# Expert-tile stages of a four-layer network: TensorE's read of two weight homes moved behind the gate and up products, and each reader loads only the plan fields that it uses

## Chip, cores and metric

One Trainium2 chip (trn2), one core. The metric is the device time of one execution in microseconds (us), the median of several runs; lower is better.

## What is computed

The reference chains four layers on x of shape (4, 512, 512), 2048 tokens of 512 channels. Each layer adds to x what a feed-forward part makes of a decayed mix of x. Layers 0, 1 and 3 are mixtures of experts, layer 2 is a dense 8-bit one. The part of layer 1, cut to what matters:

```python
selected = top_k(softmax(x @ gate_w), 8)            # 64 experts
# tokens sorted by expert, in bfloat16
g = ragged_dot(sorted_inputs, gate, group_sizes)     # 512 -> 192
u = ragged_dot(sorted_inputs, up, group_sizes)
expert_out = ragged_dot(silu(g) * u, down, group_sizes)   # 192 -> 512
out = einsum('tke,tk->te', unsorted, routing_weights)
```

Layer 0 has 16 experts (4 for each token) and a shared one, 512 -> 384 -> 512 in float32. Layer 3 has 64 experts with 64 places each, 512 -> 192 -> 512 in float32.

## The kernel before

The program is a row of stages with a barrier of all engines between them (`Stage.__exit__`, L38). The stages that matter here are the three calls of `tiles_stage`: `tiles0`, `tiles1` and `tiles3`, for layers 0, 1 and 3. An earlier stage has sorted the tokens by expert into rows in HBM; `tiles_stage` takes them tile by tile (128 rows in layers 0 and 1, 64 rows in layer 3): 97 tiles in layer 0, 192 in layer 1, 64 in layer 3.

For a tile t TensorE (PE) does four things: `turn_x` turns the tile's 128x512 input by four transposes (L1440), `gate_up` makes the gate and up products (L1452), `turn_mid` turns their gated product (L1461), and `down` makes the down product (L1470). ScalarE (ACT) copies the turned inputs and makes the exponential, VectorE (DVE) and GpSimd (POOL) finish the gate in layer 1, DVE copies the result, and a DMA stores it.

SyncE (SP) issues the loads. In its step for tile n it issues the rows of tile n+1 (`rows`, L1352), then the gate and up weights of tile n (L1364), then the down weights of tile n-2 (L1374). Weights live in a ring of four homes. A tile of the same expert as the last one needs no new weights: the DMA has a condition `cond=fresh` and moves nothing where that is zero. So both SP and PE must know at run time which expert and which home a tile has. The routing stage writes this into a small table in SBUF, `plan`, one row of four int32 fields for each tile: EXPERT, HOME, OLD_HOME (the home of an earlier tile, LAG rows back) and FRESH. In layers 0 and 1 an engine reads a row with `Planned.read` (L411), which is one TENSOR_LOAD instruction of its sequencer into four registers. SP reads twice in each step (for tile n and for tile n-2), PE once (the homes for gate_up of tile n and for down of tile n-3). Layer 3 has one tile for each expert and no plan.

Each engine's order is written out by hand in a function `step`, and `ring_steps` runs it: eight tiles are unrolled, then a loop of four steps a turn, and the rest is unrolled again; layer 0 has longer turns of twelve steps with other work beside. Before the change PE's step n is: read the plan row, turn_x(n+1), gate_up(n), turn_mid(n-2), down(n-3).

Of the kernel before, what the change touches and what calls it, by code (L numbers as in the profile page):

```python
# [6 lines left out]
ALU = mybir.AluOpType  # L7
# [12 lines left out]
class Stage:  # L20
# [5 lines left out]
    def __init__(self, nc, name):  # L26
        self.nc, self.name, self.stack = nc, name, ExitStack()
        self.sems, self.waited = [], None
# [34 lines left out]
def after(eng, sem, value):  # L63

    if not isinstance(value, int) or value > 0:
        eng.wait_ge(sem, value)  # L66
# [314 lines left out]
class Route:  # L381
# [2 lines left out]

    def __init__(self, routed, total, top, tile, capacity=None, seq_major=False):
        self.routed, self.total, self.top, self.tile, self.capacity, self.seq_major = routed, total, top, tile, capacity, seq_major
        self.picks = top + total - routed
        self.tiles = total if capacity else TOKENS * self.picks // tile + total  # L390
        self.slots = self.tiles * tile
        self.rows = self.slots + (tile if capacity else 0)
        self.row = DIM + 1 + routed if capacity else DIM
# [2 lines left out]


RING = 4
LAG = 3
EXPERT, HOME, OLD_HOME, FRESH = range(4)  # L400


class Planned:


    def __init__(self, nc, plan, total):
        self.nc, self.plan, self.total = nc, plan, total

    def read(self, eng, n):
        row = self.plan[0:1, bass.ds(n, 1), :].rearrange("a n f -> a (n f)")  # L410
        return self.nc.values_load_multi_w_load_instructions(  # L411
            row, engines=[eng.engine], min_val=0, max_val=self.total - 1,
            skip_runtime_bounds_check_because="the routing stage writes every field of the row within its bound")[1]
# [2 lines left out]
        return self.nc.s_assert_within(value, 0, top, skip_runtime_bounds_check_because="the routing stage keeps it within")  # L416

    def load_of(self, eng, n):
        fields = self.read(eng, n)
        return self.within(fields[EXPERT], self.total - 1), self.within(fields[HOME], RING - 1), self.within(fields[FRESH], 1)  # L420

    def homes(self, eng, n):
        fields = self.read(eng, n)
        return self.within(fields[HOME], RING - 1), self.within(fields[OLD_HOME], RING - 1)


STEPS = P // BATCH
# [10 lines left out]
def route_stage(nc, name, r, hT, ident, ones, before, gw_dram, expert_dram, slot_of, weight_of, plan,  # L438
# [11 lines left out]
    with Stage(nc, name) as s:  # L450
# [3 lines left out]
        total, rec, run, gsum = s.sb("total", [P, GT]), s.sb("rec", [P, GT]), s.sb("run", [P, E]), s.sb("gsum", [P, E])  # L454
# [6 lines left out]
        fresh, order, zero_n = s.sb("fresh", [1, r.tiles]), s.sb("order", [1, r.tiles]), s.sb("zero_n", [1, r.tiles])  # L461
        order_i = s.sb("order_i", [1, r.tiles], INT32)
# [82 lines left out]
        def _(dve):  # L545
# [7 lines left out]
            with dve.Fori(0, BATCH) as g:  # L553
                n = 0
                tiles = bass.ds(g * GT, GT)
# [32 lines left out]
            def then(ins):  # L588
                nonlocal done
                done += 1  # L590
                ins.then_inc(finish, 1)
                dve.wait_ge(finish, done)
# [28 lines left out]
            for g in range(BATCH):  # L621
                tiles = slice(g * GT, (g + 1) * GT)
# [6 lines left out]
            n_t = r.tiles  # L629
            column = lambda c: plan[:, 0:n_t, c]  # L630
# [5 lines left out]
            then(dve.tensor_tensor_scan(order[:, :], fresh[:, :], zero_n[:, :], -1.0, ALU.add, ALU.add))  # L636
            dve.tensor_copy(column(FRESH), fresh[:, :])
            then(dve.tensor_copy(order_i[:, :], order[:, :]))
            dve.tensor_scalar(column(HOME), order_i[:, :], RING - 1, None, ALU.bitwise_and)
            then(dve.tensor_scalar(plan[:, LAG:n_t + LAG, OLD_HOME], order_i[:, :], RING - 1, None, ALU.bitwise_and))  # L640


def send_turns(eng, tile_work, side, side_turn, turns=None):
# [624 lines left out]
def ring_steps(eng, body, tiles, lag, beside=False):  # L1268

    def side_turn(turn):
        for k in range(Ratios.STEPS):
            body(Tile(Ratios.STEPS // RING * turn + k // RING, k % RING), turn, k)

    rounds, done = (tiles - 1) // RING, 2
    if beside:
        side_turn(0)  # L1280
        with eng.Fori(1, TILES // 2 - 1) as turn:
            side_turn(turn)
        side_turn(TILES // 2 - 1)
        done = TILES // 2 * Ratios.STEPS // RING
    else:
        for n in range(done * RING):
            body(Tile(n // RING, n % RING), None, None)
    if done < rounds:
        with eng.Fori(done, rounds) as q:  # L1289
            for j in range(RING):  # L1290
                body(Tile(q, j), None, None)
    for n in range(rounds * RING, tiles + lag):
        body(Tile(n // RING, n % RING), None, None)


def tiles_stage(nc, name, r, dtype, inner, ident, x_rows, y_rows, gu_dram, d_dram, planned=None,
                beside=None, sums=None):
# [8 lines left out]
    T, n_t = r.tile, r.tiles  # L1306
# [4 lines left out]
    with Stage(nc, name) as s:  # L1311
# [17 lines left out]
        side = beside(s) if beside else None  # L1329
# [103 lines left out]
        @block.tensor  # L1433
        def _(pe):
            def turn_x(t):

                s.apart(pe, x_kept, t.n)
                s.apart(pe, xg_in[t.j], 16 * (t.q + 1))
                for kt in range(CT):
                    last = pe.transpose(ps_x[:, kt, :], xg[t.j][:, kt * P:(kt + 1) * P], ident[0:T, 0:T])  # L1440
                last.then_inc(x_turned, 1)

            def gate_up(t, at):
                b = t.j % 2
                pe.wait_ge(x_kept, t.n + 1)
                pe.wait_ge(gu_in[t.j], 16 * (t.q + 1))

                after(pe, gu_kept if low else mid_done, t.n - 1)
                halves = ((ps_g, 0, 2 * inner),) if joined else ((ps_g, 0, inner), (ps_u, inner, 2 * inner))
                for ps, lo, hi in halves:  # L1450
                    for kt in range(CT):
                        last = pe.matmul(ps[b][:, 0:hi - lo], xgT[t.j][:, kt, :], home(wgu, at, kt)[:, lo:hi],  # L1452
                                         start=kt == 0, stop=kt == CT - 1)
                last.then_inc(gu_done, 1)

            def turn_mid(t):
                s.apart(pe, mid_done, t.n + 1)

                s.apart(pe, m_kept, t.n)
                for c in range(IC):  # L1460
                    last = pe.transpose(ps_m[:, c, :], mid[t.j][:, c * IP:(c + 1) * IP], ident[0:T, 0:T])  # L1461
                last.then_inc(m_turned, 1)

            def down(t, at):
                pe.wait_ge(m_kept, t.n + 1)
                pe.wait_ge(down_in[t.j], 16 * (t.q + 1))

                after(pe, y_kept, t.n - 1)
                for c in range(IC):
                    last = pe.matmul(ps_y[t.j % 2][:, :], midT[t.j][:, c, :], home(wd, at, c), start=c == 0, stop=c == IC - 1)  # L1470
                last.then_inc(y_done, 1)

            turn_x(Tile(0, 0))

            def step(t, turn, k):
                ahead, m, d = t.back(-1), t.back(2), t.back(LAG)
                at, d_at = planned.homes(pe, t.n) if planned else (t.j, d.j)
                if ahead.exists(n_t):
                    turn_x(ahead)
                if t.exists(n_t):  # L1480
                    gate_up(t, at)
                if m.exists(n_t):
                    turn_mid(m)
                if d.exists(n_t):
                    down(d, d_at)
            ring_steps(pe, step, n_t, 3, beside=side is not None)

        @block.scalar
        def _(act):
# [392 lines left out]
def program(nc, x, f, cond, mix_w, mix_u, l0_router, l0_gate_up, l0_gate_up_scales, l0_down, l0_down_scales,  # L1882
# [11 lines left out]
    with Stage(nc, "all") as a:  # L1894
# [25 lines left out]
        def sparse(s, layer, r, dtype, inner, router, gate_up, down, slot_of, weight_of, beside=None, beside_send=None):  # L1920

            ident_in = ident_bf if dtype == BF16 else ident
            x_rows, y_rows = (rows_of(layer, n, r, dtype) for n in ("x", "y"))

            step = P * ZEROS * 4 // (DIM * mybir.dt.size(dtype))
            fills = [x_rows[lo:min(lo + step, r.rows), :] for lo in range(0, r.rows, step)]
            plan = s.sb("plan", [1, r.tiles + LAG, 4], INT32)
            route_stage(nc, f"route{layer}", r, hT, ident, ones, before, router, expert_of_tile, slot_of, weight_of, plan, fills)
            send_stage(nc, f"send{layer}", r, dtype, hT, ident, slot_of, x_rows, beside_send)
            tiles_stage(nc, f"tiles{layer}", r, dtype, inner, ident_in, x_rows, y_rows, gate_up, down, Planned(nc, plan, r.total), beside)  # L1930
            return y_rows

        def places_of(s, r):
# [9 lines left out]
        with Stage(nc, "ffn0") as s:  # L1943
            slot_of, weight_of = places_of(s, r0)
            y_rows = sparse(s, 0, r0, FP32, 384, l0_router, l0_gu, l0_dn, slot_of, weight_of,
                            beside=lambda t: Ratios(t, hT, f, decay, bonus, factor, ratios))
# [9 lines left out]
        x_rows = rows_of(3, "x", r3, FP32)  # L1956
        with Stage(nc, "float8") as keep:
# [3 lines left out]
            with Stage(nc, "ffn1") as s:  # L1961
                y_rows = sparse(s, 1, r1, BF16, 192, l1_router, l1_gu, l1_dn, slot_of, weight_of,
                                beside_send=lambda t: weights(t, ident_bf))
# [82 lines left out]
```

## Time and profile before

| what | us |
|---|---|
| median of 3 runs | 3668.68 |
| lowest, highest | 3668.19, 3684.69 |
| the profiled execution, its own time | 3665.83 |
| its span in the profile | 3664.3 |
| tiles of layer 0, with the ratios beside | about 774 to 1614 |
| tiles of layer 1 | about 2106 to 2642 |
| tiles of layer 3 | about 3284 to 3664 |

A time of the profile is counted from the start of the span. "PE" is a matmul's row, "PEld" a weight load's, and a name with q ("SPq", "PEldq") is work of an engine's sequencer, during which the engine itself is idle. "issue" as a releaser means that the engine waited for nothing that the profile shows. A wait for several semaphores is put down to the one that came last by the profile; where the engine named had long been done, it was another, often a DMA.

### The profile page before, as it was taken

How to read it: one execution, taken by the hardware profiler on the slowest of the kernel's cores; microseconds unless marked ns; L12 is line 12 of the kernel's file. 1: busy time of each engine (PE TensorE's matmuls, PEld its weight loads, DVE VectorE, ACT ScalarE, POOL GpSimd, SP SyncE). 2: the span in 40 equal slices, each digit the busy share in tenths (PEclk: the TensorE clock that was granted, in tenths of full speed). 3: DMA queues.
4: the chain of work that ended last, by engine and by line, in shares of the span. 5: the costliest groups of instructions: out<-in, count | busy, mean ns of one | idle time of the engine just before them, and what ended most of it. 6: DMA issues, size and time to landing. Idle time of an engine off the chain costs nothing. (4 is left out here: it accounts for less than half of the span.)

```text
span 3664.3 us, 45318 instructions
## 1 busy us (share of the span) xinstructions
PE 1972.2 (54%) x8343; PEld 1059.3 (29%) x8360; DVE 2367.4 (65%) x3312; ACT 1063.4 (29%) x1935; POOL 1797.4 (49%) x1938
## 2 busy tenths in 40 slices
PE   0000004159999999951411077777635444439997
PEld 0000002135555555531201033333313222323332
DVE  5686885138888888856575367777767777731211
ACT  0001000024444444410111056666524443421111
POOL 0003551555555555547057356555567777532332
PEclk9999998579999999985655589999956666669998
DMA  8976778444344343226723265455273222119996
GB/s 212 201 173 127 149 149 300 179 169 145 120 151 137 135 157 115 81 93 177 322 101 116 80 192 175 162 159 183 93 193 99 80 56 57 29 46 259 278 263 182
DMA packets 229974, 558.53 MB, mean 152 GB/s; under 512 B 75261, under 2 KB 100478, under 8 KB 222596
## 3 DMA queue, kind: packets, MB, share of 16 engines
q1 hardware_dynamic: 144868, 317.70, 27.4%
q0 software_dynamic: 60976, 187.20, 17.6%
q10 hardware_dynamic: 24048, 52.70, 6.0%
q8 instruction: 31, 0.51, 0.1%
q14 instruction: 51, 0.42, 0.0%
HBM read 636.95 MB, written 289.52 MB: 253 GB/s over the span
## 5 line engine op out<-in xcount | busy, mean ns | idle before, releaser
L1452 PE MATMUL tiles_ps_g<-tiles_wgu,tiles_xgT 128*128 (+1 forms) x2056 | 621.6, 440 | 47.5 <-issue 22.3
L1470 PE MATMUL tiles_ps_y<-tiles_wd,tiles_midT 128*128 (+2 forms) x1222 | 512.4, 536 | 5.8
L1835 POOL TENSOR_TENSOR all_hT<-all_hT 128x512 f32<-128x512 f32 x192 | 327.8, 1717 | 77.9 <-DVE all_hT L1774 70.4
L1452 PEld LDWEIGHTS tiles_ps_g<-tiles_wgu,tiles_xgT 128*128 128x128 f32 (+2 forms) x2056 | 284.0, 145 | 250.0 <-issue 138.8
L1494 ACT ACTIVATE tiles_xgT<-tiles_ps_x 128x512 bf16<-128x512 bf16 (+2 forms) x353 | 196.9, 558 | 428.1 <-PE tiles_ps_x L1440 427.7
L1420 POOL DMA_DIRECT2D l_y_rows<-tiles_y x289 | 164.3, 568 | 315.0 <-DVE tiles_y L1558 295.4
L732 POOL DMA_INDIRECT l_x_rows<-send_rows,send_picked x208 | 213.0, 1024 | 139.4 <-DVE send_picked L700 76.3
L1452 PE MATMUL tiles_ps_u<-tiles_wgu,tiles_xgT 128*128 x776 | 266.1, 486 | 0.0
L1544 DVE RECIPROCAL tiles_den<-tiles_den 128x192 bf16<-128x192 bf16 x192 | 259.8, 1353 | 6.6
L1470 PEld LDWEIGHTS tiles_ps_y<-tiles_wd,tiles_midT 128*128 128x128 f32 (+2 forms) x1222 | 170.6, 151 | 169.8 <-issue 148.7
L1506 ACT ACTIVATE tiles_sil<-tiles_ps_g 128x384 f32<-128x384 f32 (+1 forms) x161 | 68.2, 424 | 509.4 <-PE tiles_ps_u L1452 341.3
L1405 POOL DMA_INDIRECT out_rows<-tiles_y,tiles_ids x64 | 91.2, 1425 | 252.8 <-DMA out_rows<-tiles_y,tiles_ids 196.4
L503 PE MATMUL route_ps_lgT<-all_hT,route_gw 128*16 (+3 forms) x64 | 37.2, 736 | 318.0 <-DMA route_gw<-in_l_router 318.0
L1388 POOL TENSOR_TENSOR tiles_sil<-tiles_den,tiles_gu 128x192 bf16<-128x192 bf16 x192 | 104.0, 542 | 200.8 <-DVE tiles_den L1544 196.7
L921 POOL DMA_INDIRECT l_x_rows<-chain_rows,chain_picks x128 | 149.2, 1165 | 78.2 <-issue 48.7
L1452 PEld LDWEIGHTS tiles_ps_u<-tiles_wgu,tiles_xgT 128*128 128x128 f32 x776 | 147.7, 190 | 102.5
L1758 DVE RECIPROCAL all_hT<-all_hT 128x512 f32<-128x512 f32 x48 | 160.9, 3353 | 7.4 <-DVE all_hT L1756 5.9
L1774 DVE TENSOR_TENSOR_SCAN all_hT<-all_hT,all_decay 128x511 f32<-128x511 f32 x96 | 164.2, 1711 | 0.0
L1547 DVE TENSOR_TENSOR tiles_mid<-tiles_sil,tiles_ps_g 64x192 f32<-64x192 f32 x64 | 22.1, 346 | 214.5 <-ACT tiles_sil L1506 214.5
L109 PE MATMUL factors_tf_ps<-factors_condT,all_ones 128*128 128x4 f32 x2 | 0.6, 366 | 284.1 <-DMA factors_condT<-in_cond 284.1
L184 POOL DMA_DIRECT2D l_gate_up_bf<-in_l_gate_up x16 | 9.0, 560 | 287.7 <-PEq L35 287.7
L1440 PE MATMUL tiles_ps_x<-all_ident_bf,tiles_xg 128*128 128x128 bf16 x768 | 78.6, 228 | 126.5 <-issue 82.2
(302 smaller groups left out, 4617.4 us busy)
## 6 DMA issues: line engine op xcount, KB each, us to landing
tiles_wgu<-l_gate_up SPq DMA_DIRECT2D x97, 1536.0 KB
tiles_wd<-l_down SPq DMA_DIRECT2D x97, 768.0 KB
tiles_wgu<-l_gate_up_bf SPq DMA_DIRECT2D x192, 384.0 KB
l_x_rows<-route_zeros SPq DMA_DIRECT2D x24, 2048.0 KB, 29.7
tiles_wgu<-in_l_gate_up SPq DMA_DIRECT2D x64, 768.0 KB
tiles_wd<-l_down_bf SPq DMA_DIRECT2D x192, 192.0 KB
l_gate_up<-unpack_gate_up_out ACTq DMA_DIRECT2D x68, 384.0 KB
tiles_xg<-l_x_rows SPq DMA_DIRECT2D x97, 256.0 KB, 2.7
```

The lines of the kernel that those rows point to most:

```text
L732: pool.indirect_dma_start(x_rows, off, rows[j][:, :], None).then_inc(sent[j], 16)
L921: pool.indirect_dma_start(x_rows, bass.IndirectOffsetOnAxis(ap=picks[i % 3][:, k:k + 1], axis=0), rows[i % 3][:, :], None, bounds_check=r_ ...
L1388: pool.tensor_tensor(sil[t.j][:, :], den[t.j][:, :], gu[t.j][:, 0:inner], ALU.mult).then_inc(gated, 1)
L1405: pool.indirect_dma_start(sums, bass.IndirectOffsetOnAxis(ap=ids[d.j][:, :], axis=0), y[d.j][:, :], None, compute_op=ALU.add).then_inc(sum ...
L1420: pool.dma_start(y_rows[bass.ds(d.n * T, T), :], y[d.j][:, :]).then_inc(y_out[d.j], 16)
L1452: last = pe.matmul(ps[b][:, 0:hi - lo], xgT[t.j][:, kt, :], home(wgu, at, kt)[:, lo:hi], start=kt == 0, stop=kt == CT - 1)
L1470: last = pe.matmul(ps_y[t.j % 2][:, :], midT[t.j][:, c, :], home(wd, at, c), start=c == 0, stop=c == IC - 1)
L1494: act.activation(xgT[t.j][:, :, :], ps_x[:, :, :], ACT.Copy).then_inc(x_kept, 1)
L1544: dve.reciprocal(den[t.j][:, :], den[t.j][:, :]).then_inc(chain, 1)
L1758: dve.reciprocal(self.df, self.df).then_inc(self.finish, 1)
L1774: dve.tensor_tensor_scan(bwd[:, SEQ - 2::-1], data[:, SEQ - 1:0:-1], rate.broadcast_to([P, SEQ - 1]), 0.0, ALU.add, ALU.mult).then_inc(sel ...
L1835: add = lambda a, b: pool.tensor_tensor(a, a, b, ALU.add).then_inc(self.sums, 1)
```

## The change

The order of the plan's fields becomes EXPERT, FRESH, HOME, OLD_HOME, and a reader names the first and the last field that it wants: SP loads three (EXPERT to HOME), PE two (HOME and OLD_HOME). LAG, how many rows later OLD_HOME stands, goes from 3 to 4, and PE's step becomes: read, turn_mid(n-3), down(n-4), turn_x(n+1), gate_up(n). The matmuls stand in the same order as before, since turn_mid and down of one step are now what stood at the end of the last; only the read and the bound of the loop have moved against them. A number of homes other than four can be asked for, and nobody does.

```diff
 RING = 4
-LAG = 3
-EXPERT, HOME, OLD_HOME, FRESH = range(4)
+LAG = 4
+EXPERT, FRESH, HOME, OLD_HOME = range(4)
...
-    def read(self, eng, n):
-        row = self.plan[0:1, bass.ds(n, 1), :].rearrange("a n f -> a (n f)")
+    def read(self, eng, n, first, last):
+        row = self.plan[0:1, bass.ds(n, 1), first:last + 1].rearrange("a n f -> a (n f)")
...
     def load_of(self, eng, n):
-        fields = self.read(eng, n)
-        return self.within(fields[EXPERT], self.total - 1), self.within(fields[HOME], RING - 1), self.within(fields[FRESH], 1)
+        expert, fresh, home = self.read(eng, n, EXPERT, HOME)
+        return self.within(expert, self.total - 1), self.within(home, self.count - 1), self.within(fresh, 1)
 
     def homes(self, eng, n):
-        fields = self.read(eng, n)
-        return self.within(fields[HOME], RING - 1), self.within(fields[OLD_HOME], RING - 1)
+        home, old_home = self.read(eng, n, HOME, OLD_HOME)
+        return self.within(home, self.count - 1), self.within(old_home, self.count - 1)
...
-                ahead, m, d = t.back(-1), t.back(2), t.back(LAG)
+                ahead, m, d = t.back(-1), t.back(3), t.back(LAG)
                 at, d_at = planned.homes(pe, t.n) if planned else (t.j, d.j)
+                if m.exists(n_t):
+                    turn_mid(m)
+                if d.exists(n_t):
+                    down(d, d_at)
                 if ahead.exists(n_t):
                     turn_x(ahead)
                 if t.exists(n_t):
                     gate_up(t, at)
-                if m.exists(n_t):
-                    turn_mid(m)
-                if d.exists(n_t):
-                    down(d, d_at)
-            ring_steps(pe, step, n_t, 3, beside=side is not None)
+            ring_steps(pe, step, n_t, LAG, beside=side is not None)
```

PE, in the loop of `tiles1`, at the seam between two steps, before (ps_y is written by down, ps_x by turn_x, ps_g by gate_up):

```order
L1470 MATMUL tiles_ps_y<-tiles_wd,tiles_midT 128x512
L411 ISA
L411 TENSOR_LOAD ffn_plan
L56 REGISTER_ALU
L1440 MATMUL tiles_ps_x<-all_ident_bf,tiles_xg 128x128 x4
L1452 ISA
L1452 MATMUL tiles_ps_g<-tiles_wgu,tiles_xgT 128x384
```

PE, the same loop with the change (ps_m is written by turn_mid; lines are one higher):

```order
L1453 MATMUL tiles_ps_g<-tiles_wgu,tiles_xgT 128x384
L412 ISA
L412 TENSOR_LOAD ffn_plan
L56 REGISTER_ALU
L1462 MATMUL tiles_ps_m<-all_ident_bf,tiles_mid 96x128 x2
L1471 ISA
L1471 MATMUL tiles_ps_y<-tiles_wd,tiles_midT 128x512
L1471 ISA
L1471 MATMUL tiles_ps_y<-tiles_wd,tiles_midT 128x512
L56 REGISTER_ALU
L1441 MATMUL tiles_ps_x<-all_ident_bf,tiles_xg 128x128 x4
```

The read with its address instruction has moved from between down and turn_x to between gate_up and turn_mid; nothing else has moved.

SP, the first part of a step in the loop of `tiles1` with the change:

```order
L1353 DMA tiles_xg<-l_x_rows 128x512
L412 ISA
L412 TENSOR_LOAD ffn_plan
L66 REGISTER_ALU
L1365 ISA
L1365 REGISTER_ALU
L1365 DMA tiles_wgu<-l_gate_up_bf 128x1536
L412 ISA
L412 TENSOR_LOAD ffn_plan
```

On SP no instruction has moved, been added or been taken away; its two loads a step are the same instructions with three registers instead of four.

## Rows read from the trace of the kernel before

**Rows 1.** The page: busy time, share of the span and instructions of each engine.

```profile
PE 1972.2 (54%) x8343; PEld 1059.3 (29%) x8360; DVE 2367.4 (65%) x3312; ACT 1063.4 (29%) x1935; POOL 1797.4 (49%) x1938
```

**Rows 2.** Busy time by stretch: window and length, engines, PE clock, DMA share, GB/s.

```profile
774.00:1614.00 840.00, 828.17 (x2813) 472.81 (x2813) 695.28 (x594) 342.86 (x480) 461.03 (x353) 0.99 0.37 128
...
2106.00:2642.00 536.00, 386.57 (x2304) 197.06 (x2304) 416.15 (x576) 329.25 (x768) 316.97 (x575) 0.94 0.51 163
...
3284.00:3664.00 380.00, 340.44 (x1152) 128.05 (x1152) 69.67 (x128) 59.05 (x193) 111.57 (x192) 0.95 0.88 246
```

**Rows 3.** Who waited for whom, 2106 to 2644 us: total us, times, longest.

```profile
PE tiles_ps_x L1440 <- issue: 82.2, 147, 1.1
```

**Rows 4.** Waits of SP's queue: first two rows 2150 to 2600 us, then layer 0.

```profile
SPq L1364 <- PE tiles_ps_g L1452: 0.8, 4, 0.2
SPq L1374 <- PE tiles_ps_y L1470: 0.2, 1, 0.2
...
SPq L1374 <- PE tiles_ps_y L1470: 546.0, 93, 8.1
```

**Rows 5.** Timeline of SP's queue, 2301.5 to 2308 us: start, length, what.

```profile
2301.93 0.35 SPq L1364 DMA_DIRECT2D tiles_wgu<-l_gate_up_bf  x1
...
2304.87 0.09 SPq L1364 DMA_DIRECT2D tiles_wgu<-l_gate_up_bf  x1
...
2307.67 0.08 SPq L1364 DMA_DIRECT2D tiles_wgu<-l_gate_up_bf  x1
```

**Rows 6.** Timeline of PE in the same stretch; in brackets the idle time before.

```profile
2302.67 0.28 PE L1461 MATMUL tiles_ps_m<-all_ident_bf,tiles_mid 128*96 128x128 bf16 x2
2303.01 0.60 PE L1470 MATMUL tiles_ps_y<-tiles_wd,tiles_midT 96*128 x2
2304.01 0.38 PE L1440 MATMUL tiles_ps_x<-all_ident_bf,tiles_xg 128*128 128x128 bf16 x4 [0.39 <-issue]
2305.65 0.82 PE L1452 MATMUL tiles_ps_g<-tiles_wgu,tiles_xgT 128*128 x4 [1.27 <-ACT tiles_xgT L1494]
```

**Rows 7.** Line L1352 on SP, 2106 to 2644 us: ns min/median/max, first and last start.

```profile
L1352 SPq DMA_DIRECT2D tiles_xg<-l_x_rows x192: 327/349/425, 2106.4 to 2628.9; - x192
L1352 SPq FUSED_REGOPS  x180: 51/58/71, 2125.2 to 2622.2; - x180
L1352 SPq MOVE tiles_xg<-l_x_rows x180: 29/29/29, 2125.3 to 2622.3; - x180
```

**Rows 8.** Line L1364 on SP, 2150 to 2600 us, the same columns.

```profile
L1364 SPq FUSED_REGOPS  x162: 173/173/173, 2151.3 to 2599.7; - x162
L1364 SPq ALU_OP  x162: 32/35/37, 2151.5 to 2599.9; - x162
...
L1364 SPq DMA_DIRECT2D tiles_wgu<-l_gate_up_bf x161: 82/93/353, 2151.6 to 2597.6; - x161
```

**Rows 9.** Line L411, the plan reads, 2106 to 2644 us, the same columns.

```profile
L411 SPq TENSOR_LOAD <-ffn_plan x384: 292/300/617, 2107.2 to 2633.8; - x192
L411 SPq FUSED_REGOPS  x270: 46/52/93, 2125.7 to 2622.8; - x135
L411 PEldq TENSOR_LOAD <-ffn_plan x195: 327/332/742, 2109.3 to 2639.6; - x195
```

**Rows 10.** PE's groups, 2150 to 2600 us: count, busy us, mean ns, idle before them.

```profile
L1452 PE MATMUL tiles_ps_g<-tiles_wgu,tiles_xgT 128*128 x648 | 143.2, 347 | 29.8 <-issue 13.0 <-ACT tiles_xgT L1494 12.1 <-DMA tiles_wgu<-l_gate_up_bf 4.6
...
L1470 PE MATMUL tiles_ps_y<-tiles_wd,tiles_midT 96*128 x324 | 104.3, 406 | 4.9
...
L1440 PE MATMUL tiles_ps_x<-all_ident_bf,tiles_xg 128*128 128x128 bf16 x648 | 66.0, 227 | 84.9 <-issue 76.3 <-DMA tiles_xg<-l_x_rows 8.2
...
L1461 PE MATMUL tiles_ps_m<-all_ident_bf,tiles_mid 128*96 128x128 bf16 x326 | 48.0, 231 | 4.2 <-POOL tiles_mid L1391 1.7 <-issue 0.2
```

**Rows 11.** Line L411, the plan reads of layer 0, 770 to 1620 us.

```profile
L411 SPq TENSOR_LOAD <-ffn_plan x194: 292/299/1233, 774.3 to 1584.4; - x194
L411 PEldq TENSOR_LOAD <-ffn_plan x100: 328/532/1145, 777.1 to 1602.0; - x100
```

More of the change, by code:

```diff
@@ L381, with __init__ @@
 class Route:
-    def __init__(self, routed, total, top, tile, capacity=None, seq_major=False):
+    def __init__(self, routed, total, top, tile, capacity=None, seq_major=False, homes=4):
+        self.homes = homes
         self.routed, self.total, self.top, self.tile, self.capacity, self.seq_major = routed, total, top, tile, capacity, seq_major
@@ L398, with __init__ @@
 RING = 4
-LAG = 3
-EXPERT, HOME, OLD_HOME, FRESH = range(4)
+LAG = 4
+EXPERT, FRESH, HOME, OLD_HOME = range(4)
 class Planned:
-    def __init__(self, nc, plan, total):
-        self.nc, self.plan, self.total = nc, plan, total
-    def read(self, eng, n):
-        row = self.plan[0:1, bass.ds(n, 1), :].rearrange("a n f -> a (n f)")
+    def __init__(self, nc, plan, r):
+        self.nc, self.plan, self.total, self.count = nc, plan, r.total, r.homes
+    def read(self, eng, n, first, last):
+        row = self.plan[0:1, bass.ds(n, 1), first:last + 1].rearrange("a n f -> a (n f)")
         return self.nc.values_load_multi_w_load_instructions(
@@ L638, in _ @@
             then(dve.tensor_copy(order_i[:, :], order[:, :]))
-            dve.tensor_scalar(column(HOME), order_i[:, :], RING - 1, None, ALU.bitwise_and)
-            then(dve.tensor_scalar(plan[:, LAG:n_t + LAG, OLD_HOME], order_i[:, :], RING - 1, None, ALU.bitwise_and))
+            dve.tensor_scalar(column(HOME), order_i[:, :], r.homes - 1, None, ALU.bitwise_and)
+            then(dve.tensor_scalar(plan[:, LAG:n_t + LAG, OLD_HOME], order_i[:, :], r.homes - 1, None, ALU.bitwise_and))
 def send_turns(eng, tile_work, side, side_turn, turns=None):
@@ L1929, in sparse @@
             send_stage(nc, f"send{layer}", r, dtype, hT, ident, slot_of, x_rows, beside_send)
-            tiles_stage(nc, f"tiles{layer}", r, dtype, inner, ident_in, x_rows, y_rows, gate_up, down, Planned(nc, plan, r.total), beside)
+            tiles_stage(nc, f"tiles{layer}", r, dtype, inner, ident_in, x_rows, y_rows, gate_up, down, Planned(nc, plan, r), beside)
             return y_rows
```

## The prediction

> **What bounds the kernel now.** I read the page's engine line first, then busy time by stretch, then the waits of PE and of SP's queue, and last the two timelines side by side. Over the whole span no engine is full; DVE is the busiest at 65% [rows 1]. So the change has to be judged stage by stage, and it touches three stages only [rows 2].
>
> In layer 0 PE is busy 828.17 of 840.00 us. The array is the bound; SP's queue waited 546.0 us there for down products of PE [rows 4]. In layer 3 nobody reads a plan, and PE is busy 340.44 of 380.00 us [rows 2].
>
> Layer 1 is the stage with slack: 536.00 us for 192 tiles is 2.79 us a tile, of which PE is busy 386.57/192 = 2.01, DVE 416.15/192 = 2.17, ACT 1.71 and POOL 1.65 [rows 2]. The view of PE's waits offers a culprit at once: 82.2 us before turn_x, in 147 places, ended by "issue" [rows 3]. That is where the read of the homes stands, and in the timeline 0.39 us of idle lies there [rows 6]. It is tempting to book these 82.2 us as the gain. The question is whether PE's own path sets the time of a tile.
>
> It doesn't, and the waits of SP's queue show it: between 2150 and 2600 us SP waited 0.8 + 0.2 = 1.0 us in all, against 546.0 us in layer 0 [rows 4]. A queue that never waits is itself the bound. Its pace is the pace of the stage: the rows of a tile are issued 192 times from 2106.4 to 2628.9 us, 522.5/191 = 2.74 us apart [rows 7]. What fills a step of SP can be listed: two plan reads of 0.300 [rows 9], three DMA issues (0.349 for the rows, 0.09 or 0.35 for each of the weights, by whether they move anything) [rows 5, 7], two address computations of 0.173 with 0.035 behind each [rows 8], smaller ones of 0.052 and 0.058 [rows 7, 9], and the steps between instructions.
>
> PE only follows. The gate and up weights issued at 2301.93 are what PE waits 1.27 us for before the products at 2305.65 [rows 5, 6]; the row names ACT's copy, but that copy belongs to the step before. PE's own step without such waits is (450.0 - 29.8 - 8.2 - 4.2)/162 = 2.52 us, with its idle time at the read still in it [rows 10]. That is 0.27 us under the 2.79 of the stage. What PE saves, it waits longer for the next load.
>
> **The change, part by part.**
>
> *The read behind gate_up.* It is the same work of PE's sequencer: one read of 0.332 us and its address instruction [rows 9]. It takes nothing from a sequencer's step to stand elsewhere in it. In the timeline the sequencer is nearly never held up by the array in a step without waits: idle time comes before turn_x, and small gaps before the other parts. So most of the 0.39 us of idle before turn_x would turn up before turn_mid, with the longer gate_up (0.82 us against 0.60 for down [rows 6]) to cover it. The best case by that is 0.22 us of PE a tile, the worst nothing. On the path it is 0 in both cases, because the cover is SP's step. If SP were not there, it would be up to 0.22 x 192 = 42 us.
>
> *The read of two fields instead of four on PE.* If a read costs by the field, (0.332 - 0.029)/4 = 0.076 us each, the 0.029 being the shortest instruction of a sequencer in sight, a MOVE [rows 7]. Two fields are 0.15 us of PE's step, which falls from 2.52 to 2.37. On the path: 0, under the same cover.
>
> *The read of three fields instead of four on SP.* This is the only part that lies on the path. All 384 reads of SP in layer 1 lie in it [rows 9]. No row shows a read of another size than four, so the price of a field must be bounded. From above: a read is nothing but its fields, 0.300/4 = 0.075 us, and 384 x 0.075 = 28.8 us. From below: one transfer brings all fields together and the fourth is free, 0 us; a loss I exclude, since the three are the first three of the same row. Between them I take the value with the fixed part of a MOVE: (0.300 - 0.029)/4 = 0.068, and 384 x 0.068 = 26.0 us. I choose near the upper end because the sequencer's other instructions have lengths that grow with what they do (0.029, 0.035, 0.058, 0.173 [rows 7, 8]) and the read is the longest of those that move no data.
>
> Two pages of the Trainium skill speak to this and disagree. "Runtime: NRT & Kernel Launch", section "Instruction fetch mechanics", says that such a load takes about 200 ns for each register, even in bulk, when it reads HBM. Here four registers from SBUF took 300 ns, so the size does not hold in this trace; taken literally the sum would be an estimate of 384 x 0.2 = 77 us.
>
> *SP's queue otherwise.* No DMA, wait or branch of SP is added or moved. Its orders in layer 0 get shorter too, but there it waits 546.0 us: nothing.
>
> *What comes next after SP.* SP's step becomes 2.79 - 2 x 0.068 = 2.65 us. PE is at 2.52 or less, DVE is busy 2.17 us. So the whole 26.0 us should show; past 0.27 us a tile PE would take over.
>
> *Loop bounds.* The branch of PE's loop now stands between gate_up and the read. Layer 0 reads are already hidden behind products in the array at 0.532 us and up to 1.145 each [rows 11], and a branch is smaller. Layer 3 has the same products before the branch or longer ones. 0 us for both; the loop has one more unrolled step at its end and the same total.
>
> *Sum.* 3665.8 (the profiled execution) - 26.0 = 3639.8 us. The median of the runs is 2.9 us above that execution, so the forecast as a median is 3643 us, 0.7% less. A measurement of this kernel can tell about 0.5%, 18 us, from no change.
>
> **The rivals.**
>
> *A flat read.* The fourth field costs little or nothing, since the row is fetched as a whole. For it: PE's and SP's reads lie within 10% of each other and are very even, 292 to 300 ns from shortest to median. Against it: nothing but the argument above, so it is a serious rival. Time: 3669 us if free, 3651 where a field costs 0.048 us (384 x 0.048 = 18 us). The decision is at that price. "DMA: Bandwidth & Descriptors", section "Latency and other measured facts", gives such loads a floor of about 600 ns; the trace's 292 ns is below it, but its kind of rule, a floor that fields don't change, speaks for this rival and by it the sum is 3669.
>
> *PE's idle time was on the path.* Then the moved read gives up to 42 us, the two fields 0.15 x 192 = 29 us, and SP's 26 us don't count: 3669 - 71 = 3598 us at most. For it: the 82.2 us of idle [rows 3]. Against it: SP's 1.0 us of waiting and the weights that PE waits for right after their issue.
>
> *Slower: the read in its new place is stretched.* It now runs while gate_up streams its operands. In layer 0, where reads stand behind long float32 products, they took 0.532 us in the middle and 1.145 at most [rows 11], against 0.332 in layer 1. At 0.532 PE's step is 2.72, still below 2.79. It decides from 0.27 us more a read; at 1.145 the step is 2.52 + 0.81 = 3.33, 0.54 over, and the kernel takes 3669 + 0.54 x 192 = 3773 us. Against it: the read stood behind products before, too, and two fields give less to stretch.
>
> *The change does nothing measurable at all* is the flat read at its lower end.
>
> **How the numbers follow.** Forecast, a field costs 0.048 us or more and SP's step shrinks: 0.50. Flat or nearly flat read: 0.41. PE's idle time was on the path: 0.05. Stretched read: 0.04. The range takes the first two whole: from 3669 - 28.8 less a few us of scatter, 3637, to 3669 with as much above, 3671. The first and the third case are faster by over 0.5%: 0.55. The second is within 0.5%: 0.41. The fourth is slower: 0.04.
>
> **What would show it.** In the profile after: SP's reads in layer 1 with a median near 0.232 us (flat: 0.300), PE's near 0.18 (flat: 0.332); the rows of a tile issued 2.60 us apart instead of 2.74; SP's queue still waiting only a few us in layer 1; PE's idle time before turn_x gone, some of it before turn_mid, and its waits at gate_up and turn_x for loads not smaller; layers 0 and 3 as long as before. Wrong would be: SP's queue waiting for PE in layer 1, or reads that are shorter with a stage that isn't.

## The result, and the profile after

| | before | with the change |
|---|---|---|
| median, us (4 runs each) | 3671.37 | 3820.64 |
| lowest, highest, us | 3668.19, 3684.69 | 3818.88, 3821.95 |
| span of the profiled execution, us | 3664.3 | 3820.4 |

The ratio is 1.0400, with a 95% interval of 1.0384 to 1.0417. The change makes the kernel 149 us slower. I had forecast 26 us less. Of the later executions of the kernel before, all but one lie between 3660.63 and 3685.22 us; that one, at 5996.73 us, is left out of the ratios below.

The page's engine line and the busy time by stretch (window and length; PE, PEld, DVE, ACT and POOL; PE clock, DMA share, GB/s) with the change:

```profile
PE 2056.0 (54%) x8343; PEld 1090.8 (29%) x8360; DVE 2362.9 (62%) x3312; ACT 1074.2 (28%) x1935; POOL 1796.9 (47%) x1938
```

```profile
774.00:1614.00 840.00, 829.26 (x2813) 472.59 (x2813) 695.04 (x594) 342.95 (x480) 460.96 (x353) 0.99 0.37 128
2109.00:2794.00 685.00, 466.76 (x2304) 225.44 (x2304) 411.20 (x576) 339.26 (x768) 316.78 (x576) 0.78 0.41 128
```

Layer 0 is as it was. Layer 1 has the same 2304 products, but takes 685 us for them instead of 536 [rows 2]. That is 149 us, the whole difference. DVE, ACT and POOL do the same work in it as before. PE's busy time grew by 80 us with the same products: the granted clock, a mean over the stretch, is 0.78 of full speed there against 0.94 before. So the engine line, where PE gained 84 us, points to the wrong engine.

The plan reads of layer 1 with the change (ns min/median/max, first and last start):

```profile
L412 SPq TENSOR_LOAD <-ffn_plan x384: 663/670/1141, 2109.6 to 2787.3; - x192
L412 SPq FUSED_REGOPS  x270: 46/52/93, 2133.4 to 2772.4; - x135
L412 PEldq TENSOR_LOAD <-ffn_plan x196: 529/535/847, 2111.5 to 2790.5; - x196
```

This is the line to see. SP's read of three fields takes 670 ns where the read of four took 300; PE's read of two takes 535 where four took 332 [rows 9]. Even the shortest of 384 is 663 ns, so it isn't a stretched few. And 384 x 0.370 = 142 of the 149 us by the medians. Added up one by one, the 384 reads took 121.0 us before and 272.6 us with the change, 151.5 us more, because the stretched ones among them grew too. The reads alone account for the whole loss.

The issue of a tile's rows on SP, and the waits of SP's queue between 2150 and 2750 us (us in total, times, longest):

```profile
L1353 SPq DMA_DIRECT2D tiles_xg<-l_x_rows x192: 327/350/427, 2108.8 to 2780.6; - x192
```

```profile
SPq L1365 <- PE tiles_ps_g L1453: 0.2, 1, 0.2
SPq L1375 <- PE tiles_ps_y L1471: 0.2, 1, 0.2
```

The issues stand (2780.6 - 2108.8)/191 = 3.52 us apart, where they stood 2.74 apart [rows 7]; from the first to the last it is 671.8 us in place of 522.5, again 149 us more. SP's queue waited 0.4 us in 600. It was the bound before and it still is, with a longer step. The issue itself is unchanged at 350 ns.

PE's groups between 2150 and 2750 us (count, busy us, mean ns, idle before them and what ended it):

```profile
L1453 PE MATMUL tiles_ps_g<-tiles_wgu,tiles_xgT 128*128 x672 | 186.0, 414 | 73.1 <-issue 49.7 <-ACT tiles_xgT L1495 14.3 <-DMA tiles_wgu<-l_gate_up_bf 9.0
L1471 PE MATMUL tiles_ps_y<-tiles_wd,tiles_midT 96*128 x334 | 133.0, 490 | 1.5
L1441 PE MATMUL tiles_ps_x<-all_ident_bf,tiles_xg 128*128 128x128 bf16 x672 | 81.3, 256 | 40.4 <-DMA tiles_xg<-l_x_rows 39.8
L1462 PE MATMUL tiles_ps_m<-all_ident_bf,tiles_mid 128*96 128x128 bf16 x334 | 57.7, 264 | 75.5 <-issue 49.3 <-POOL tiles_mid L1392 25.6
```

Before turn_x the idle time ended by "issue" is gone, and turn_x now waits 39.8 us for rows, which were a matter of 8.2 us before [rows 10]. Idle time has turned up before turn_mid, where the read now stands, and before gate_up it grew from 29.8 to 73.1 us for about as many tiles (168 here, 162 there). PE waits for what SP issues too late; a mean product of gate_up takes 414 ns instead of 347, at the lower clock.

The waits of SP's queue in layer 0, 774 to 1614 us:

```profile
SPq L1375 <- PE tiles_ps_y L1471: 460.1, 93, 7.7
SPq L1365 <- PE tiles_ps_u L1453: 11.7, 3, 6.1
```

In layer 0 the queue waited 546.0 us for down before [rows 4], and 460.1 now, 86 us less. Its 194 reads there took 69.4 us in all before and 159.5 now, 90 us more. Where the queue had slack, it paid with slack, and PE was busy 829.26 of the 840 us in place of 828.17.

### The profile page after: what moved, and what is told of

It reads as the page before. It is cut to its first block and busy times, and to the rows that moved or that the text cites. A ratio compares the mean times of both kernels' runs of the same rounds, so it can differ in the third digit from the quotient of the medians.

```text
span 3820.4 us, 45326 instructions
## 1 busy us (share of the span) xinstructions
PE 2056.0 (54%) x8343; PEld 1090.8 (29%) x8360; DVE 2362.9 (62%) x3312; ACT 1074.2 (28%) x1935; POOL 1796.9 (47%) x1938
## 5 line engine op out<-in xcount | busy, mean ns | idle before, releaser
L1453 PE MATMUL tiles_ps_g<-tiles_wgu,tiles_xgT 128*128 (+1 forms) x2056 | 661.7, 463 | 101.9 <-issue 55.8
L1471 PE MATMUL tiles_ps_y<-tiles_wd,tiles_midT 128*128 (+2 forms) x1222 | 540.9, 562 | 2.5 <-issue 0.5
L1453 PEld LDWEIGHTS tiles_ps_g<-tiles_wgu,tiles_xgT 128*128 128x128 f32 (+2 forms) x2056 | 292.9, 150 | 315.6 <-issue 198.7
L1542 DVE TENSOR_SCALAR tiles_den<-tiles_sil 128x192 bf16<-128x192 bf16 x192 | 46.6, 243 | 288.3 <-ACT tiles_sil L1505 288.0
L1513 ACT ACTIVATE tiles_midT<-tiles_ps_m 96x256 bf16<-96x256 bf16 (+2 forms) x353 | 135.9, 385 | 31.0 <-PE tiles_ps_m L1462 28.4
## 6 DMA issues: line engine op xcount, KB each, us to landing
l_x_rows<-route_zeros SPq DMA_DIRECT2D x24, 2048.0 KB, 29.8
```

Of the source, the lines that this page charges most:

```text
L1513: act.activation(midT[t.j][:, :, :], ps_m[:, :, :], ACT.Copy).then_inc(m_kept, 1)
```

## The experiments

The change has three parts: the place of the read in PE's order, the size of PE's read, and the size of SP's. The first three kernels take them one at a time.

**e1_order_alone**: the order, the LAG and the names of the change, but every reader loads all four fields and picks its own.

```diff
-        row = self.plan[0:1, bass.ds(n, 1), first:last + 1].rearrange("a n f -> a (n f)")
+        row = self.plan[0:1, bass.ds(n, 1), :].rearrange("a n f -> a (n f)")
...
-            ...)[1]
+            ...)[1][first:last + 1]
```

> The change with its order (PE's read behind gate_up, LAG 4) and the new order of the fields, but every read takes all four fields. Theory A, the narrower reads cost the time: SP's 384 reads in layer 1 are back at 0.300 us instead of 0.670, the kernel is within 5 us of the kernel before (3668 to 3676 us). Theory B, the order costs it (PE's read or the loop's bound in the new place): SP's queue waits on PE in layer 1 and the kernel stays near 3820 us.

Measured: 3673.33 us (median of 10), ratio 1.0005 (0.9995 to 1.0015). The new order costs nothing and gives nothing. The plan reads of layer 1 are back at the old values:

```profile
L412 SPq TENSOR_LOAD <-ffn_plan x384: 292/299/712, 2110.9 to 2637.4; - x192
L412 PEldq TENSOR_LOAD <-ffn_plan x196: 327/333/762, 2112.9 to 2643.2; - x196
```

**e2_sp_three**: the kernel before, with the new order of the fields, where SP alone loads three.

```diff
-EXPERT, HOME, OLD_HOME, FRESH = range(4)
+EXPERT, FRESH, HOME, OLD_HOME = range(4)
...
     def load_of(self, eng, n):
-        fields = self.read(eng, n)
+        fields = self.read(eng, n, EXPERT, HOME)
```

> The kernel before, order and LAG as before, but SP reads three fields; PE still reads four. Theory A: SP's reads last 0.670 us, 384 x 0.370 = 142 us more, 3808 to 3825 us, all of it in layer 1. Theory B: as before, 3668 to 3676 us.

Measured: 3820.21 us, ratio 1.0408 (1.0391 to 1.0426). That is the whole slowdown from one part. Its plan reads from 2106 us on, which leaves out SP's first:

```profile
L411 SPq TENSOR_LOAD <-ffn_plan x383: 664/670/1147, 2107.1 to 2780.5; - x192
L411 PEldq TENSOR_LOAD <-ffn_plan x195: 327/333/697, 2107.0 to 2786.1; - x195
```

PE's reads are untouched here, and the time is the same as with the full change.

**e3_pe_two**: the kernel before, where PE alone loads two fields (HOME and OLD_HOME, in the same new order of the fields).

```diff
     def homes(self, eng, n):
-        fields = self.read(eng, n)
-        return self.within(fields[HOME], RING - 1), self.within(fields[OLD_HOME], RING - 1)
+        fields = self.read(eng, n, HOME, OLD_HOME)
+        return self.within(fields[0], RING - 1), self.within(fields[1], RING - 1)
```

> The kernel before, order and LAG as before, but PE reads two fields; SP still reads four. PE's reads go from 0.332 to 0.535 us. Theory A (SP's queue sets the pace, PE's step of 2.52 us has 0.27 us to spare): PE's step is 2.72 us, still under SP's 2.79, 3668 to 3680 us. Theory C (both reads are on the path): 0.2 x 192 = 39 us more, 3707 to 3712 us.

Measured: 3677.43 us (median of 10), ratio 1.0019 (1.0006 to 1.0032). PE's reads take 0.20 us longer and the kernel about 7 us:

```profile
L411 SPq TENSOR_LOAD <-ffn_plan x384: 293/299/612, 2108.4 to 2637.8; - x192
L411 PEldq TENSOR_LOAD <-ffn_plan x195: 530/534/973, 2110.4 to 2645.3; - x195
```

PE's own step is 2.52 + 0.20 = 2.72 us by this, still just under the stage's 2.79, so SP's step covers all but a little of it. SP's pace for the rows of a tile is the old one, (2630.2 - 2107.6)/191 = 2.74 us:

```profile
L1352 SPq DMA_DIRECT2D tiles_xg<-l_x_rows x192: 328/350/425, 2107.6 to 2630.2; - x192
```

The view of PE's waits, 2150 to 2600 us, shows what the read used up (its first five lines):

```profile
PE tiles_ps_x L1440 <- issue: 124.0, 158, 1.3
PE tiles_ps_g L1452 <- issue: 2.1, 7, 0.5
PE tiles_ps_g L1452 <- ACT tiles_xgT L1494: 1.2, 1, 1.2
PE tiles_ps_m L1461 <- POOL tiles_mid L1391: 1.2, 1, 1.2
PE tiles_ps_g L1452 <- DMA tiles_wgu<-l_gate_up_bf: 1.0, 2, 0.7
```

Of the 29.8 us of idle before gate_up and the 8.2 of waiting for rows [rows 10] little is left, and the idle time at the read has grown by as much and more, from 76.3 to 124.0 us.

**e4_sizes**: what is the price of a read by its size? In layer 0 SP's queue has hundreds of us of slack, so there the second read of a step may cost what it likes. In the loop of layer 0 each of the twelve steps of a turn got a read of its own kind in place of the read of fields 0 to 3; some are cut in two that together give the row, some go on into the next rows.

```diff
+    def probe(self, eng, n, k):
+        flat = self.plan.rearrange("a n f -> a (n f)")
+        cut = lambda at, count: flat[0:1, bass.ds(n * 4 + at, count)]
...
+        if k == 0:
+            f = load(cut(0, 1))[1]
+            f = f + load(cut(1, 3))[1]
...
-                        e, at, fresh = planned.load_of(sp, d.n)
+                        e, at, fresh = planned.load_of(sp, d.n) if turn is None else planned.probe(sp, d.n, k)
```

> The kernel before with SP's second read in the loop of layer 0, where SP waits for PE in any case, split or widened: 1, 2, 3, 4, 5, 6, 7 and 8 fields from the start of a row, 1 to 4 fields from its second, third and fourth field. It measures the price of a read by size and start; the time of the kernel stays at 3668 to 3685 us. Theory D, four fields are one access and any other number goes field by field: 1 field about 0.3, 2 about 0.50, 3 0.67, 4 0.30, 5 over 0.9, 8 either 0.3 to 0.5 (two accesses of four) or about 1.6 us (by the field). Theory E, the aligned start decides too: four fields from the second, third or fourth field of a row take 0.8 us or more instead of 0.30.

Measured: 3664.25 us in a single run, within the 3660.63 to 3685.22 of the kernel before, so the probes cost no time of the kernel that can be told. SP's plan reads from 770 to 1620 us, a row for each kind (L412 is the untouched first read of a step):

```profile
L412 SPq TENSOR_LOAD <-ffn_plan x100: 296/303/539, 771.4 to 1581.4; - x100
L431 SPq TENSOR_LOAD <-ffn_plan x7: 673/677/927, 852.8 to 1464.1; - x7
L434 SPq TENSOR_LOAD <-ffn_plan x7: 476/506/776, 862.3 to 1472.7; - x7
L436 SPq TENSOR_LOAD <-ffn_plan x8: 670/1264/1378, 776.0 to 1481.6; - x8
L437 SPq TENSOR_LOAD <-ffn_plan x8: 268/270/277, 776.7 to 1483.0; - x8
L439 SPq TENSOR_LOAD <-ffn_plan x8: 297/302/380, 779.1 to 1489.2; - x8
L441 SPq TENSOR_LOAD <-ffn_plan x8: 536/542/1417, 787.5 to 1497.7; - x8
L443 SPq TENSOR_LOAD <-ffn_plan x8: 730/740/891, 793.1 to 1506.2; - x8
L445 SPq TENSOR_LOAD <-ffn_plan x8: 927/1340/1852, 798.7 to 1514.7; - x8
L447 SPq TENSOR_LOAD <-ffn_plan x8: 521/706/1472, 808.8 to 1523.2; - x8
L449 SPq TENSOR_LOAD <-ffn_plan x8: 273/712/802, 817.8 to 1531.7; - x8
L450 SPq TENSOR_LOAD <-ffn_plan x8: 872/881/1282, 818.4 to 1532.0; - x8
L452 SPq TENSOR_LOAD <-ffn_plan x8: 477/483/492, 825.9 to 1540.2; - x8
L453 SPq TENSOR_LOAD <-ffn_plan x8: 1023/1182/1669, 826.4 to 1540.7; - x8
L455 SPq TENSOR_LOAD <-ffn_plan x8: 681/897/1542, 834.7 to 1548.7; - x8
L456 SPq TENSOR_LOAD <-ffn_plan x8: 874/900/1182, 836.5 to 1549.8; - x8
L458 SPq TENSOR_LOAD <-ffn_plan x8: 297/300/343, 843.1 to 1557.2; - x8
```

The median is no use where half of eight reads are stretched by something else, so the shortest of each kind is read. What stretches them, no run shows. The lines are, in words:

| fields from the start of a row | line | shortest, ns |
|---|---|---|
| field 3 alone; field 0 alone | L437; L449 | 268; 273 |
| fields 0 and 1 | L452 | 477 |
| fields 0 to 2 | L436; L455 | 670; 681 |
| two from field 2; three from field 1 | L434; L431 | 476; 673 |
| fields 0 to 3 | L439; L458 | 297; 297 |
| five, six, seven from field 0 | L441; L443; L445 | 536; 730; 927 |
| eight from field 0 | L447 | 521 |
| four from field 1, from 2, from 3 | L450; L453; L456 | 872; 1023; 874 |

A read costs 0.07 us and 0.20 for each field, with one exception: four fields that begin at a multiple of four cost 0.30 together, about as much as one alone. Eight from such a start fit two such groups (0.52); five, six and seven fit a group and one, two or three single fields (0.54, 0.73, 0.93). Four from field 1 or 3 fit four singles (0.87); four from field 2 took 1.02 at the shortest, which the rule doesn't explain. I had expected over 0.9 us for five fields (Theory D), and that was wrong. So the old read was the one cheap form, and the change took a single field away from it. PE's two fields in e3_pe_two, which began at field 2, cost it 0.20 us more than its four (0.534 against 0.333), much as on SP (0.476 against 0.297).

The Trainium skill, "Runtime: NRT & Kernel Launch", section "Instruction fetch mechanics", puts such a load from HBM at about 200 ns for each register even in bulk. The steps from one field to two and to three agree with that size (209 and 193 ns, from 268, 477 and 670), though the plan lies in SBUF; the rows for an aligned four (297 ns) and eight (521 ns) don't.

**g1_pe_seven and g2_pe_seven_moved**: e1_order_alone shows that the place of the read is free while SP is the bound. Is it free where PE is the bound? Both kernels let PE read seven fields in place of four, the slowest read from the start of a row in the table, so that PE's step exceeds SP's; the first keeps the order of before, the second has that of the change. SP reads four. The plan has one spare row more.

```diff
     def homes(self, eng, n):
-        fields = self.read(eng, n)
+        row = self.plan.rearrange("a n f -> a (n f)")[0:1, bass.ds(n * 4, 7)]
+        fields = self.nc.values_load_multi_w_load_instructions(row, ...)[1]
```

> The kernel before, but PE reads seven fields at once instead of four (0.93 + 0.03 us instead of 0.332, by the measured prices), which makes PE the bound: its step goes from 2.52 to 3.15 us, 0.36 over SP's 2.79, so 0.36 x 192 = 69 us more, 3730 to 3745 us. If PE had no slack it would be 0.63 x 192 = 121 us more, 3790 us.

> Seven fields on PE in the order of the change (read behind gate_up, LAG 4), SP with four. It tells what the place is worth where PE is the bound. Theory S: the sequencer's path is as long wherever the read stands, equal to g1_pe_seven within 8 us. Theory H: gate_up's 0.82 us in the array covers 0.22 us more of the read than down's 0.60, 42 us under g1_pe_seven, about 3695 us.

Measured: 3768.33 us, ratio 1.0268 (1.0244 to 1.0292), and 3771.84 us, ratio 1.0283 (1.0258 to 1.0308). The two intervals overlap, and the 42 us that a better cover by gate_up would have given are excluded. PE's seven fields took 1.059 us, 0.73 more than the four:

```profile
L424 PEldq TENSOR_LOAD <-ffn_plan x195: 1053/1059/1456, 2116.1 to 2741.0; - x195
```

That is more than the 0.96 I had priced, which is the larger part of why the first came out above the 3730 to 3745 us that I expected. With 1.059 the step of PE is 2.52 + 0.73 = 3.25 us, 0.46 over 2.79, and 192 x 0.46 = 88 us; by the ratio the kernel took 98 us more than before. The 10 us between are 0.05 us a tile. PE's mean product of gate_up was longer here too, 382 ns against 347 [rows 10], which may be part of it; no run separates that. The step of 2.52 us that the prediction gave PE was sound to within this. Without any slack the longer read would have cost 192 x 0.73 = 140 us. SP's queue is no longer the bound: between 2150 and 2600 us, in the first kernel, it waits for PE:

```profile
SPq L1377 <- PE tiles_ps_y L1473: 62.3, 82, 2.0
SPq L1367 <- PE tiles_ps_g L1455: 0.3, 2, 0.2
```

The place of the idle time moves with the read, and its amount changes little. PE's groups with idle time of note, 2150 to 2600 us, in the order of before and then in that of the change:

```profile
L1443 PE MATMUL tiles_ps_x<-all_ident_bf,tiles_xg 128*128 128x128 bf16 x548 | 60.3, 241 | 144.9 <-issue 144.5
L1464 PE MATMUL tiles_ps_m<-all_ident_bf,tiles_mid 128*96 128x128 bf16 x276 | 44.1, 248 | 1.4
```

```profile
L1445 PE MATMUL tiles_ps_x<-all_ident_bf,tiles_xg 128*128 128x128 bf16 x544 | 64.6, 253 | 0.6
L1466 PE MATMUL tiles_ps_m<-all_ident_bf,tiles_mid 128*96 128x128 bf16 x274 | 45.2, 254 | 129.2 <-POOL tiles_mid L1396 81.0 <-issue 47.9
```

In the second kernel 81.0 of the 129.2 us are put down to POOL's product, which turn_mid needs. Once, at 2301.54 us, that product starts and takes 0.54 us, and turn_mid follows at 2302.20 after 1.08 us of idle. So the pair shows that the place gives no time; it doesn't show whether gate_up covers a part of the read that is then lost again to the wait for POOL.

**f1_sp_keeps and f2_sp_keeps_moved**: if SP's step is the bound, fewer reads must help. SP reads the row of tile n for the gate and up weights, and two steps later reads it again for the down weights. In layer 1 these kernels keep the row's registers from the first use where both steps stand in the same unrolled piece; SP then makes 284 reads for 384. The first is otherwise the kernel before, the second has the order of the change; all reads are of four fields.

```diff
+            held = {}
...
-                        e, at, fresh = planned.load_of(sp, t.n)
+                        e, at, fresh = held[at_hand(t)] = planned.load_of(sp, t.n)
...
-                        e, at, fresh = planned.load_of(sp, d.n)
+                        known = turn is None and at_hand(d) in held and (isinstance(d.n, int) or t.j >= 2)
+                        e, at, fresh = held[at_hand(d)] if known else planned.load_of(sp, d.n)
```

> The kernel before, but SP keeps the fields of a row in registers where the row of tile n-2 was read two steps ago in the same unrolled part or loop body of layer 1 (third and fourth step of the loop), so two of the loop's eight reads fall away. Theory A (SP's queue is the bound of layer 1): a read with its address instruction and the steps between is about 0.42 us, half of one a tile is 0.21, SP's step goes from 2.79 to 2.58, 0.21 x 180 = 38 us less, 3625 to 3640 us; PE, at 2.52, is just not the bound yet. Theory F (something else, such as the landing of the weights, holds the stage): 3655 to 3672 us.

> The same with PE's read behind gate_up (LAG 4, four fields a read). Theory S, the place of PE's read is free because its sequencer does the same work: equal to f1_sp_keeps within 5 us. Theory H, gate_up in the array covers more of the read: up to 12 us under f1_sp_keeps, where PE has become the later one.

Measured: 3651.02 us, ratio 0.9946 (0.9926 to 0.9966), and 3648.52 us, ratio 0.9946 (0.9925 to 0.9967). Both are faster than the kernel before by about 20 us. The first lies between the two ranges that I had set, 3625 to 3640 if SP's queue is the bound and 3655 to 3672 if something else is, so its time alone decides nothing; the pace of SP's issues does. In the first, from 2095 to 2625 us, the issue of gate and up weights, and its reads from 2106 us on:

```profile
L1366 SPq DMA_DIRECT2D tiles_wgu<-l_gate_up_bf x192: 82/93/497, 2105.1 to 2601.3; - x192
```

```profile
L411 SPq TENSOR_LOAD <-ffn_plan x283: 293/300/752, 2105.9 to 2600.6; - x142
L411 SPq FUSED_REGOPS  x270: 46/52/93, 2121.0 to 2592.1; - x135
```

The pace is (2601.3 - 2105.1)/191 = 2.60 us, where the rows of a tile were 2.74 apart [rows 7]: 0.14 x 192 = 27 us for 100 reads, close to their bare 0.300 each. Added up one by one, SP's reads took 92.5 us in place of 121.0. So the pace of the stage followed the reads, as it must where SP's queue is the bound. The address instructions on that line are 270 in both kernels [rows 9]; I had counted them as removed, which is a part of the reason that it was less than the 38 us I expected. The interval of the ratio is a gain of 12 to 27 us. And PE is now near its own step. Its waits from 2150 to 2600 us:

```profile
PE tiles_ps_x L1443 <- issue: 97.3, 164, 1.3
PE tiles_ps_g L1455 <- ACT tiles_xgT L1497: 5.1, 5, 1.5
PE tiles_ps_g L1455 <- issue: 3.6, 10, 0.6
```

At gate_up and turn_x the waits for loads are about 11 us in place of 38.0 [rows 10]. Whether a faster SP would give more was not run; the 2.52 us of PE leave it some 0.08 us a tile. The two kernels differ by 2.5 us, as they should if the place is free, but since PE isn't clearly the later one in either, they test it weakly.

## Why the prediction was wrong

*What bounds layer 1: right.* SP's queue, which waits for nothing, sets the pace. Lengthening SP's read alone gives the whole loss (e2_sp_three), taking reads from it gives time back (f1_sp_keeps), and lengthening PE's read by 0.20 us shows only 7 us (e3_pe_two). The 82.2 us of idle before turn_x [rows 3] were rightly not booked.

*The moved read: right.* 0 on the path (e1_order_alone), and no gain where PE is the bound either (g1_pe_seven against g2_pe_seven_moved). I had allowed up to 0.22 us a tile of PE's step off the path; where that would have shown in the time, it didn't.

*PE's read of two fields: the path right, the size and its sign wrong.* I gave it 0.15 us less; it took 0.20 us more. SP's step hid it, all but a little.

*SP's read of three fields: this is the step that failed.* The text bounded its price by 0 and 28.8 us of gain, with "a loss I exclude, since the three are the first three of the same row". The reason given is no reason: that three fields are part of a row says which bytes are wanted, and nothing of how a sequencer fetches them. All rows of before had one size only, four fields, so the division 0.300/4 took a total for a sum of equal parts. Measured, a field costs 0.20 us, and the group of four costs 0.30 as a whole, so the three are 0.67: 384 x 0.370 = 142 us lost where 26 were to be won. With the stretched reads counted as they are, 151.5 us. The size was wrong, and the sign with it: the loss was the case that the text had shut out. No chance was given to it, since the 0.04 for a slower kernel belonged to another mechanism, PE's read in its new place.

*The rule of the Trainium skill: read and then set aside on the wrong ground.* The prediction took its 200 ns for each register, saw 300 ns for four, and concluded that the size did not hold here. As the price of one more field it held wherever the fields don't fill an aligned group of four, and such a group was all that the trace showed. By itself it would not have given the loss either: as I used it, it made three fields cheaper than four.

*The rivals.* A flat read would have left SP's reads at 300 ns; they are at 670. PE's idle time was not on the path. The slower rival put the loss into PE's read, stretched in its new place; e1_order_alone has PE's reads there at 333 ns. Its threshold of 0.27 us was nevertheless about right: 0.20 us more a read costs 7 us (e3_pe_two), and with 0.73 us more PE takes over and the kernel is 98 us slower (g1_pe_seven).

*Of the signs named ahead*, SP's queue without waits and the idle time before turn_x gone came true. The reads' medians and the pace of 2.60 us were wrong.

## What to carry to other kernels

A queue that waits for nothing is the bound, and every instruction of it is on the path: look at each sequencer's waits before the engines' idle time. The price of an instruction at another size can't be got by dividing the one size that a trace shows, and both signs stay possible until a second size is measured; a stage where that queue has slack is a good place to measure it, since the table of e4_sizes cost the kernel nothing. Where two or more fields of a group are loaded in this way, load the whole group of four from a start that is a multiple of four, also where some of the values aren't needed.

## What the runs showed of the hardware

- A sequencer's load of one 4-byte field from SBUF takes 0.27 us on SP, of two 0.48 and of three 0.67 (e4_sizes, the shortest of each kind). Four that begin at a multiple of four take 0.30 together (0.33 on PE), five, six and seven from there 0.54, 0.73 and 0.93 (seven on PE 1.05), and eight 0.52. Four from field 1 or 3 take 0.87, from field 2 1.02.
- The same number of fields, four, thus costs 0.30 us or 0.87 and more by its start alone.
- The Trainium skill, "DMA: Bandwidth & Descriptors", section "Latency and other measured facts", gives loads of this kind a floor of about 600 ns; a single field here took 268 ns, so the measurement decides against it for a plan in SBUF.
- In layer 1 PE's granted clock was 0.78 with the change against 0.94 before, and a mean product of gate_up took 414 ns against 347. More idle time alone doesn't explain it: in e3_pe_two PE was busy 369.66 of the 536 us from 2106 on, less than the 386.57 before [rows 2], and its clock was 0.98. The lower clock had no part in the loss, since the queue that set the pace waited 0.4 us in 600 for PE.
